# Two-stage layer (entmax memory attention, causal attention and experts): normalisations at the stage seams, four chunks per turn, output products by halves

**Profiler page.** The page is one execution under the profiler, slowest core; times in us unless marked ns, Lnnn a source line. Parts: engine busy times, 40 slices in busy tenths (PEclk is TensorE's granted clock), DMA queues, the critical chain, the costliest instruction groups (busy, mean ns, idle before and its releaser), DMA issues. The chain is left out here.

```text
span 2275.3 us, 32819 instructions
## 1 busy us (share of the span) xinstructions
PE 1940.4 (85%) x9330; PEld 1552.6 (68%) x9330; DVE 1368.2 (60%) x3720; ACT 1042.7 (46%) x2461; POOL 676.6 (30%) x1040
## 2 busy tenths in 40 slices
PE   5664579998899978998899978999899887999898
PEld 4553466777677765776777766777677765776777
DVE  4799945442888855441888873442688884444211
ACT  1475624442565543441556552443355653444111
POOL 0345413330243312430233431332033330342022
PEclk9878689999999989999999988999999997999899
DMA  2222211101233202110232301110122301110164
GB/s 95 90 87 99 73 41 45 35 28 36 77 109 99 75 10 79 35 35 12 77 102 98 105 13 65 41 35 7 65 93 98 114 27 62 40 35 21 40 203 158
DMA packets 75828, 151.08 MB, mean 66 GB/s; under 512 B 9328, under 2 KB 36720, under 8 KB 75696
## 3 DMA queue, kind: packets, MB, share of 16 engines
q1 hardware_dynamic: 65328, 139.04, 18.6%
q10 hardware_dynamic: 10368, 10.49, 1.4%
HBM read 134.16 MB, written 15.34 MB: 66 GB/s over the span
## 5 line engine op out<-in xcount | busy, mean ns | idle before, releaser
L722 POOL TENSOR_SCALAR r_True<-R_True,tau_True 128x256 f32<-128x256 f32 x432 | 197.6, 476 | 324.1 <-DVE tau_True L1009 324.1
L399 PE MATMUL bank<-tT_hi,wgu 128*128 128x512 f32 x800 | 286.1, 418 | 6.1 <-DMA wgu<-wgu_split 4.5
L982 DVE BATCH_NORM_STATS2 bn_True<-r_True 128x6 f32<-128x512 f32 x432 | 271.6, 693 | 10.9 <-ACT r_True L871 10.1
L382 POOL TENSOR_TENSOR act_g<-act_g,cwB 128x512 f32<-128x512 f32 x88 | 111.9, 1272 | 459.2 <-ACT act_g L417 459.2
L1194 POOL TENSOR_SCALAR prob_rest<-prob_rest,rinv_rest 128x128 f32<-128x128 f32 x192 | 135.8, 724 | 321.8 <-DVE rinv_rest L1361 321.8
L871 ACT ACTIVATE r_True<-R_True,neg_tau_True 128x256 f32<-128x256 f32 x432 | 180.0, 501 | 105.3 <-DVE tau_True L1009 105.3
L760 PE MATMUL bank<-fold_G,wT_True 128*128 128x256 f32 x768 | 174.8, 381 | 17.0 <-ACT R_True L860 17.0
L409 PE MATMUL bank<-wd,hidden 128*128 128x256 f32 x800 | 186.9, 379 | 1.2 <-DVE hidden L425 1.2
L399 PEld LDWEIGHTS bank<-tT_hi,wgu 128*128 128x128 f32 x800 | 152.5, 191 | 42.9 <-DMA wgu<-wgu_split 4.9
L760 PEld LDWEIGHTS bank<-fold_G,wT_True 128*128 128x128 f32 x768 | 144.7, 190 | 42.9 <-ACT R_True L860 22.2
L409 PEld LDWEIGHTS bank<-wd,hidden 128*128 128x128 f32 x800 | 151.9, 190 | 22.9 <-issue 1.6
(11 more groups left out here) (302 smaller groups left out, 4073.9 us busy)
## 6 DMA issues: line engine op xcount, KB each, us to landing
wgu<-wgu_split SPq DMA_DIRECT2D x100, 512.0 KB, 3.4
wqkv_rest<-in_wqkv SPq DMA_DIRECT2D x48, 384.0 KB, 3.1
wgu_split<-parts SPq DMA_DIRECT2D x25, 512.0 KB, 2.8
wd<-in_wd SPq DMA_DIRECT2D x100, 128.0 KB, 3.5
cwB<-cw_dram SPq DMA_DIRECT2D x32, 256.0 KB, 4.0
whole<-in_wgu SPq DMA_DIRECT2D x25, 256.0 KB, 3.3
wqkv_first<-in_wqkv SPq DMA_DIRECT2D x16, 384.0 KB, 3.0
wo_rest<-in_wo ACTq DMA_DIRECT2D x3, 2048.0 KB, 10.7
```

What stands on the lines that cost most here:

```text
L382: pool.tensor_tensor(self.act_g[:, n % 2, :], self.act_g[:, n % 2, :], self.cwB[:, n % BUFS, :], ALU.mult).then_inc(m.weighted_ready, 1)
L399: last = pe.matmul(self.ps[bank[which]][:, :], self.wgu[:, n % BUFS, w, which, c, :], t[:, c, :], start=(i == 0), stop=(i == len(terms) - 1))
L722: last = pool.tensor_scalar(r[:, i, j, e, :], R[:, pair[i], j, e, :], BIG, tau[:, i, 2 * j + e:2 * j + e + 1], ALU.min, ALU.max)
L982: dve.bn_stats(bn[:, k % 2, i, j, :], r[:, i, j, :, :].rearrange("p e n -> p n e")).then_inc(m.stats_done, 1)
```

**Timings so far.**

| what | before |
|---|---|
| median of 3 runs (lowest to highest) | 2277.61 us (2275.75 to 2278.07) |
| the profiled execution: its own time, its span | 2277.09 us, 2275.3 us |
| TensorE (PE) busy | 1940.4 us, 85% |
| VectorE (DVE) busy | 1368.2 us, 60% |
| ScalarE (ACT), GpSimd (POOL) busy | 1042.7 us, 676.6 us |
| PE busy with L399 (gate and up), 100 chunks | 286.1 + 159.1 us |
| PE busy with L409 (down), 100 chunks | 186.9 us |
| one wait of L810 (transposes of the inputs) for xn, from L949, 1060 to 1120 us | 5.1 us |

**Computes.**

```
x = x + memory_attention(layernorm(x))
    # inner: Q = layernorm(., g_state, b_state) @ Wq.T; 8 heads of 128; memory of 256 rows
    # 3 steps: w = entmax15(Q K' * beta); Q = w V      then @ Wo.T
x = x + ffn(layernorm(x))
    # ffn: h = rmsnorm(x, ln1_w); causal softmax attention, 16 heads of 128;
    #      y = x + attention @ wo
    #      t = rmsnorm(y, ln2_w); router softmax over 16 experts, top 6, renormalised
    #      y + sum of weighted experts (176 wide) + shared expert (352 wide), silu gates
```

**Change tried.** The input norm of the next sequence, its transposes and copies move to the end of the causal stage (for the first sequence, into setup). The layer norm ahead of causal attention is made tile by tile at the end of the memory stage. The RMS norm ahead of the experts is made for three tiles at the end of the causal stage and for the fourth at the start of the next. Four chunks go into each turn, also the sixth, and one behind it. The output products of memory attention go in halves, into the banks of the scores (0 and 1). The router's selection is spread over the first turn, and one chunk's work on each engine takes another place in the order. The third and fourth evaluation's update has fewer operations, the Newton root three iterations where it had four, and the first operand of causal attention's split is copied by ScalarE. Each last tile's first residual sum goes to GpSimd, and the first head's weights are loaded a stage ahead. The sequences are kept in another order of places in `x_all`.

```diff
-SLOTS = 5
-SMALL_OPS = 54
+SLOTS = 4
+SMALL_OPS = 49
@@ inverse_root
-    for _ in range(4):
+    for _ in range(3):
@@ setup: DVE, PE and ACT
+            normalise_inputs(dve, m, x_all, stats, place(0), 0)
+            for pair in PAIRS:
+                transpose_inputs(pe, m, ps, ident, 0, pair, (5, 7)[pair[0] // 2])
+            keep_inputs(act, m, ps, stats, 0)
@@ new
+def normalise_states(dve, m, x_all, b, lo, hi, steps):
+    dve.wait_ge(m.x_ready, b * TB + hi)
+    dve.nop(nofuse=True)
+    spread(dve, m, lambda t: x_all[:, place(b) * TB + t, :], lo, hi, m.lead_step, steps, b)
...
+    inverse_root(dve, m.root[:, lo:hi, :], m.arg[:, lo:hi, :], m.half[:, lo:hi, :], m.term[:, lo:hi, :], m.lead_step, steps, b)
+    for t in range(lo, hi):
+        dve.tensor_scalar(m.xn[:, t, :], x_all[:, place(b) * TB + t, :], m.mv[:, t, 0:1], m.root[:, t, 1:2],
+                          ALU.subtract, ALU.mult).then_inc(m.hn_ready, 1)
+def transpose_states(pe, m, ps, ident, b, lo, hi, banks):
+    for t in range(lo, hi):
+        pe.wait_ge(m.hn_ready, b * TB + (t + 1))
+        for c in range(DC):
+            last = pe.transpose(ps[banks[c]][:, t * P:(t + 1) * P], m.xn[:, t, c * P:(c + 1) * P], ident[:, :])
+    last.then_inc(m.hnT_done, 1)
+def add_attention(dve, m, ps, b, lo, hi):
+    for t in range(lo, hi):
+        dve.wait_ge(m.ao_done, b * TB + (t + 1))
+        dve.tensor_tensor(m.y[:, t, :], m.y[:, t, :], ps[t][:, 0:D], ALU.add).then_inc(m.dve_step, 1)
+def normalise_y(dve, m, b, lo, hi, steps):     # statistics, root, scaled rows into tT
...
+def transpose_y(pe, m, ps, ident, b, lo, hi):
+    for t in range(lo, hi):
+        pe.wait_ge(m.yn_ready, b * TB + (t + 1))
...
@@ memory stage, PE: the turns
+                    elif coming < STEPS:
+                        up(at)
+                        down(at - 1)
+                        transpose_r(other[0], last_s)
+                        scores(other[0], coming, 0)
+                        up(at + 1)
+                        down(at)
+                        transpose_r(other[1], last_s)
+                        scores(other[0], coming, 1)
+                        down(at + 1)
+                        up(at + 2)
+                        scores(other[1], coming, 0)
+                        up(at + 3)
+                        down(at + 2)
+                        scores(other[1], coming, 1)
+                    else:
+                        up(at)
+                        down(at - 1)
+                        up(at + 1)
+                        down(at)
+                        up(at + 2)
+                        down(at + 1)
+                        transpose_r(other[0], last_s)
+                        project(other[0], FRONT)
+                        up(at + 3)
+                        down(at + 2)
+                        project(other[0], BACK)
+                        up(LAST)
+                        transpose_r(other[1], last_s)
@@ memory stage, PE: behind the turns
-            if beside:
-                down(STEPS * 2 * SLOTS - 1)
-            for t in PAIRS[1]:
-                transpose_r(t, STEPS - 1)
-            for t in PAIRS[1]:
-                project(t)
+            t2, t3 = PAIRS[1]
+            project(PAIRS[0][1], ALL)
+            transpose_r(t2, STEPS - 1)
+            project(t2, FRONT)
+            transpose_r(t3, STEPS - 1, FRONT)
+            project(t2, BACK)
+            transpose_r(t3, STEPS - 1, BACK)
+            pe.wait_ge(m.wT_ready, b * (NS * 4) + NS * 4)
+            transpose_states(pe, m, ps, ident, b, 0, 2, (2, 3))
+            project(t3, FRONT)
+            down(LAST - 1)
+            down(LAST)
+            project(t3, BACK)
+            transpose_states(pe, m, ps, ident, b, 2, 3, (6, 7))
+            pe.wait_ge(m.hT_by_act, b * (2 * DC + 1) + DC)
+            transpose_states(pe, m, ps, ident, b, 3, 4, (2, 3))
@@ memory stage, DVE: behind the turns
-            final(PAIRS[1][0], STEPS - 1)
-            if beside:
-                experts.result(dve)
-            output(PAIRS[1])
+            finals(PAIRS[1][0], STEPS - 1)
+            finals(PAIRS[1][1], STEPS - 1)
+            chunk(LAST)
+            output(0)
+            output(1)
+            normalise_states(dve, m, x_all, b, 0, 2, lead)
+            output(2)
+            normalise_states(dve, m, x_all, b, 2, 3, lead)
+            if beside:
+                experts.result(dve)
+            output(3)
+            normalise_states(dve, m, x_all, b, 3, 4, lead)
@@ causal stage, PE: behind the heads
             head(b, H - 1, 1, H // 2 - 1)
+            pe.wait_ge(m.v_saved, b * H + (H + 1))
+            transpose_inputs(pe, m, ps, ident, b + 1, PAIRS[0], 4)
...
+            output(0, range(H - 1))
             transpose_prob(b, H - 1)
             attend(b, H - 1, 1)
...
+            transpose_inputs(pe, m, ps, ident, b + 1, PAIRS[1], 4)
...
+            output(0, range(H - 1, H))
...
+            for t in range(1, TB):
+                output(t, range(H))
+            pe.wait_ge(m.hT_ready, (b + 1) * TB + TB)
+            transpose_y(pe, m, ps, ident, b, 0, TB - 1)
```

More of the change, by code:

```diff
@@ L262, in _, with place @@
                 last.then_inc(fold_done, 1)
+def place(b):
+    return B - 1 if isinstance(b, int) and b == 0 else b - 1
 class Shared:
@@ L273, in shared @@
     m.cwT = tile("cwT", [E, S])
+    m.xn, m.hT, m.first_w = tile("xn", [P, TB, D]), tile("hT", [P, DC, S]), tile("first_w", [P, 3, DC, HD])
+    m.bn, m.mv = tile("bn_x", [P, TB, 6]), tile("mv_x", [P, TB, 2])
+    m.arg, m.root, m.half, m.term = (tile(n, [P, TB, 2]) for n in ("arg_x", "root_x", "half_x", "term_x"))
     m.tT_hi, m.tT_lo = tile("tT_hi", [P, DC, S], F32R), tile("tT_lo", [P, DC, S], F32R)
@@ L324, in _, with load_first, spread @@
             dve.sem_inc(m.hidden_ready, 2)
+def load_first(sp, m, io, b):
+    if isinstance(b, int) and b == B:
+        return
+    sp.wait_ge(m.qkv_done, b * (3 * H) + 6)
+    sp.dma_start(m.first_w[:, :, :, :], io["wqkv"][0]).then_inc(m.first_w_in, 16)
+def spread(dve, m, of, lo, hi, step_done, steps, i):
+    for t in range(lo, hi):
+        dve.bn_stats(m.bn[:, t, :], of(t)).then_inc(step_done, 1)
+        steps.more()
+    dve.wait_ge(step_done, steps.value(i, steps.n))
+    dve.nop(nofuse=True)
+    for t in range(lo, hi):
+        dve.bn_aggr(m.mv[:, t, :], m.bn[:, t, :]).then_inc(step_done, 1)
+        steps.more()
+    dve.wait_ge(step_done, steps.value(i, steps.n))
@@ L327 @@
+def transpose_y(pe, m, ps, ident, b, lo, hi):
+    for t in range(lo, hi):
+        pe.wait_ge(m.yn_ready, b * TB + (t + 1))
+        for c in range(DC):
+            last = pe.transpose(ps[4 + c][:, t * P:(t + 1) * P], m.tT[:, c, t * P:(t + 1) * P], ident[:, :])
+    if hi == TB:
+        last.then_inc(m.ynT_done, 1)
 class Experts:
@@ L465, with __init__ @@
 class Router:
-    def __init__(self, nc, ctx, m, ps, io, x_all, stats, hn, b, where):
+    def __init__(self, nc, ctx, m, ps, io, stats, b, where):
         tile = lambda n, s, d=F32: ctx.enter_context(nc.sbuf_tensor(f"{n}_{where}", s, d))
[L472 to L475, removed]
+        self.m, self.ps, self.io, self.b, self.stats = m, ps, io, b, stats
+        self.steps, self.norm_steps = Tally(per_body=ROUTER_STEPS), Tally(per_body=NORM_STEPS, before=NORM_FIRST)
         self.gate = tile("gate", [P, DC, E])
@@ L491, in store_weights, with last_rows, whole_rows @@
         sp.nop(nofuse=True)
[L493 to L520, removed]
-        m, b = self.m, self.b
[L522 to L526, removed]
+    def last_rows(self, dve):
+        add_attention(dve, self.m, self.ps, self.b, TB - 1, TB)
+        normalise_y(dve, self.m, self.b, TB - 1, TB, self.norm_steps)
+        assert self.norm_steps.n + NORM_FIRST == NORM_STEPS
+    def whole_rows(self, pool):
+        m, b = self.m, self.b
+        pool.wait_ge(m.yn_ready, b * TB + TB)
+        pool.wait_ge(m.last_kept, b + 1)
+        pool.tensor_tensor(m.y[:, TB - 1, :], m.y[:, TB - 1, :], m.x_last[:, :], ALU.add).then_inc(m.y_whole, 1)
     def keep_tokens(self, act):
@@ L624, in _ @@
         def _(pool):
+            router.whole_rows(pool)
+            router.keep_rest(pool)
             for n in range(OWN, CH):
@@ L649, in _ @@
         def _(dve):
[L650 to L651 removed]
+            router.last_rows(dve)
             router.select(dve)
@@ L725, in sweep @@
                     pool_n.more()
+            if beside:
+                router.whole_rows(pool)
+                router.keep_rest(pool)
             for s in range(STEPS):
                 for pair in PAIRS:
-                    chunk(slot(s, pair, 0) - 1)
+                    last = turn(s, pair) == 2 * STEPS - 1
                     chunk(slot(s, pair, 0))
[L731 to L737, removed]
+                    if last:
+                        chunk(slot(s, pair, 1))
+                    sweep(pair, 1, s, 0)
+                    sweep(pair, 1, s, 1)
+                    if not last:
```

(194 more changed lines are left out.)

415 lines of the change are left out of this document (202 added, 213 removed).

**Forecast.** It took memory attention beside experts as bound by TensorE and VectorE together, the first memory stage by VectorE. Terms of 16, 16, 18, 21, 12 and 8 us sum to 91; taking a little less, it predicted 2192 us, between 2150 and 2240.

**Outcome.** The kernel now needs 2.3% less time.

The changed kernel takes 2224.84 us (median of 4 runs, 2223.89 to 2226.28), the kernel before 2277.04 us beside it. The ratio is 0.9772, with a 95% interval of 0.9755 to 0.9789: 52 us faster. The profiled execution took 2224.99 us, its span is 2223.2 us. PE is busy for 1919.7 us (86%), DVE for 1389.5 us (62%), ACT for 1043.5 us, POOL for 694.8 us.

A forecast was written before the change was run, and what follows sets the result against it.

The forecast's parts named there:

- Seam out of causal attention: Leaving causal attention, norm chain hides behind scores and router spreads over first turn: 5 us three times, 3 at end, 18 us.
- A chunk less shortens each of the front turns by 4 us: Memory stages with experts: five chunks leave the first five turns, which fall from 43 to about 39 us, 20 us saved.
- The last turn takes back 13 us: Memory stages with experts: last turn takes back about 13 of 20 us once idle PE fills; 7 us net, three times.
- filled waits: Waits of 4.6, 1.7 and 1.5 us between final transposes get projections and down products: 4 us, four times, 16 us.
- The strongest way to lose: DVE chains keep front turns long, last turn grows 31 us: 60 us lost in three periods against 40 won, 2298 us.
- Seam into causal attention: PE idles about 8 us between last projection and first product; last tile's chain remains: 4 us saved, four times, 16 us.
- First stage: First memory stage, without experts, bound by VectorE: shorter update, moved input norm and the order give 12 us.
- The granted clock rises at the seam: Granted clock of 0.70 at the seam, if it rises, gives perhaps 2 us, four times: 8 us.

**Why the prediction was partly right, and where it missed.**

The prediction was 91 us of gain in sum, of which it took a little less, 2192 us, with a range of 2150 to 2240. The kernel took 2224.8 us: faster, as forecast, but by 52 us.

The main cause of the gain is four chunks of experts per turn in a new order of the work on all engines. With four chunks per turn in the old order the kernel took 2331.6 us; with the new order in the middle turns of the stages with experts, and nothing else, it took 2273.7 us. Its middle turns take 40.0 us, as in the changed kernel, where they took 44.4 us: in the second sequence four of them fell from 177.6 to 161.1 us. Alone this gains nothing against the kernel before, as last turn and tail give it back. The new last turn and tail take 70.2 us where that kernel's, in the old order, take 91.1 us with the same chunks. This second part is the order, the output products by halves and the norm tile by tile together; of these only the norm was taken back alone (13.6 us in four seams). The main cause of what is missing is one new wait: expert weights whose load stands on SyncE behind the store of the router's weights. With the two loads put ahead of the store, and nothing else, the kernel took 2187.3 us; the wait cost 37.5 us.

- **Seam out of causal attention: the norm hides and the router is spread over the first turn, 18 us saved.** This is the step that failed. The router's later place also made its store late, 585.8 us where TensorE was through three chunks, and SyncE could issue no load until then. The first turn of the second sequence grew from 63.1 to 74.6 us, 9.8 us of it one wait for the expert weights. The kernel's text shows it without a trace: the load order on SyncE was unchanged, and I looked only at the engines that compute. Even without that wait the turn takes 64.5 us, 1.4 us more than before, though it holds a chunk less; in it the granted clock is 0.92 where it was 1.00. The causal stages, where the norm went, became 3.9 us shorter, all four together.
- **A chunk less shortens each of the front turns by 4 us.** The size held for the four middle turns (177.6 to 161.1 us), the reason did not. With four chunks per turn and nothing else changed, four such turns took 176.0 us in the second sequence and 179.0 us in the next two, TensorE waited 4.2 us for VectorE at the head of a turn, and its granted clock was 0.96 to 0.92 where it was 1.00. With TensorE's head of the turn reordered as well they took 173.6 us, with all engines reordered 160.1 us. So this size came out right by the order, which the sum had not counted.
- **The last turn takes back 13 us.** Less the 4 us of the seam, the 4 us of filled waits and the 2 us of clock that were counted for the same stretch, last turn and tail should have grown by 3 us. They became 2.3 us shorter (72.5 to 70.2 us), though they hold five chunks: projections by halves and down products stand between the transposes. So this was some 5 us a sequence too high, 16 us in three, which made up for a part of the first miss. In the old order the same chunks cost 18.7 us there.
- **The strongest way to lose, 2298 us: the front turns do not shorten and the last turn grows.** It is what four chunks in the old order do. That kernel has nothing of the 40 us that this sum counted as won elsewhere, so the sum for it is 2338 us; it took 2331.6 us. In the changed kernel it did not come about because of its order, which the prediction had not weighed.
- **Seam into causal attention: 4 us, four times, and filled waits, 4 us, four times.** The mechanism of the seam was right. With the norm made for four tiles at once the kernel took 13.6 us more, 3.4 us a seam. TensorE's wait there is 4.4 us, from 6.6 us; the last tile's chain stays, as said. The tail fell by 5.1 us in the second sequence and by 6.7 us in the first (37.8 to 31.1 us). What the filled waits gave alone was not measured.
- **First stage: 12 us from a shorter update, the moved input norm and the order.** With the seam's 8 us it is 20 predicted and 17.9 measured, but the parts were mis-sized. For the update 5.4 us were counted, five operations of 0.18 us in each of six turns; with the old update put back, the first stage's turns kept their 38.2 us, and the whole kernel took 2228.8 us, a difference of 4 us that its interval does not part from none. With four chunks per turn as the only change, the stage came to its end 5.8 us earlier, which the prediction had not counted. And the 46 us that it took for a turn there were a window: before, the turns of this stage took 38.5 to 39.8 us, the last 34.6 us.
- **The granted clock rises at the seam, 8 us.** It rose in the tail, from 0.79 to 0.96, and fell in the first turn, from 1.00 to 0.89. What each is worth in time was not measured alone.

With the loads put ahead the gain against the kernel before is 89.8 us, close to the 91 of the sum. That is in part luck: the experts alone at the end gave 10.5 us where 3 were counted and last turn and tail came out shorter, while the first turn, counted as some 9 us shorter with its seam, is 1.4 us longer.

Each engine has its own instruction stream and meets the others only through semaphores: so the Trainium skill, "Trainium Architecture — The Big Picture", section "Inside one NeuronCore". The trace agrees: SyncE waited for the router's weights until 585 us, and three weight loads, whose buffers TensorE had read for the last time at 561, 565 and 578 us, went out at 588.8 us, once it was through.

Open: which of the reordered engines carries the rest of the gain of the middle turns, how much of it is the granted clock, and how the old five chunks would do in the new order, was not tried.

**What to carry to other kernels.**

When work moves to another place in a program, go through the queue that issues transfers too: each load behind a wait in its program order is as late as that wait, whatever its buffer says. Where two engines are both busy for nine tenths of a turn, taking work off one may gain nothing by itself (four turns of 177.6 us took 176.0 to 179.0 us here). It was the order on all engines, tried as one piece, that turned the slack into time. Before work is given to an idle stretch, write down the order in which it will stand there: the same five chunks cost 18.7 us in the last turn and tail as they stood, and nothing in the changed kernel, where the order, the halves of the products and the norm were new together.

**What the hardware showed that was not expected.**

In the first turn of the kernel after, TensorE's granted clock drops to 0.50, its 1.2 GHz level, though the stage is meant to be without a gap there. Windows of that stretch:

```profile
540.00:547.00 7.00, 7.00 (x35) 6.11 (x34) 5.62 (x23) 1.57 (x4) 0.72 (x1) 1.00 0.21 80
547.00:550.00 3.00, 0.37 (x3) 0.14 (x1) 2.96 (x7) 2.83 (x7) 0.00 (x0) 0.96 0.00 0
550.00:554.00 4.00, 3.97 (x17) 3.91 (x18) 3.83 (x9) 2.51 (x6) 2.50 (x2) 0.50 0.01 4
554.00:560.00 6.00, 6.00 (x23) 4.94 (x22) 3.65 (x23) 2.99 (x5) 3.64 (x8) 0.78 0.00 0
```

TensorE was fully busy up to 547 us, then for 0.37 of 3 us (it waited 2.7 us for ScalarE's copy of `tT`), and the clock was at its lower level as it took up work again. The 16 gate products took 3.59 us, where the kernel before needed 1.85 us:

```profile
568.38 1.85 PE L549 MATMUL bank<-gate_beside,tT 128*128 128x16 f32 x16
550.03 3.59 PE L665 MATMUL bank<-gate_beside,tT 128*128 128x16 f32 x16 [2.65 <-ACT tT L648]
```

The kernel with the loads put ahead shows the same fall, 0.50 in 550 to 554. The Trainium skill, "TensorE: Matmul & The Clock Gate", section "What's actually happening", has the two levels of 1.2 and 2.4 GHz, set by how busy the engine has been; the trace agrees, with 0.50 behind the idle stretch and 1.00 from 560 us on. A short wait at a seam can thus cost more than itself. Not each wait does: in the kernel before, TensorE was busy for 3.84 of the 6 us from 571 us on, and the granted clock stayed 1.00.
